# First stage: token-shift mix from two scaled parts, gate product in PSUM, fixed PSUM banks

**Profile.** The page is one execution under the profiler, slowest core; times in us unless marked ns, Lnnn a source line. Parts: engine busy times, 40 slices in busy tenths (PEclk is TensorE's granted clock), DMA queues, the critical chain, the costliest instruction groups (busy, mean ns, idle before and its releaser), DMA issues.

```text
span 3567.2 us, 81840 instructions
## 1 busy us (share of the span) xinstructions
PE 3432.6 (96%) x29136; PEld 1792.5 (50%) x29136; DVE 3284.9 (92%) x6290; ACT 2626.5 (74%) x4874; POOL 676.7 (19%) x383
## 2 busy tenths in 40 slices
PE   7999799999999999999999999999999998999996
PEld 5666444444444444444444444444444445878785
DVE  8999699999999999999999999999999974778785
ACT  2333258888888888888888888888888885555653
POOL 6889500000000000000000000000000002455554
PEclk9999779999999999999999999999999999999998
DMA  4444601121111122111111211111121120112110
GB/s 144 135 135 123 148 3 24 31 34 24 24 24 24 24 33 33 24 23 25 23 24 30 36 23 24 25 24 24 31 35 24 24 63 29 53 55 72 49 60 24
DMA packets 92139, 159.12 MB, mean 45 GB/s; under 512 B 18624, under 2 KB 54944, under 8 KB 85344
## 3 DMA queue, kind: packets, MB, share of 16 engines
q1 hardware_dynamic: 91744, 153.86, 19.5%
HBM read 93.01 MB, written 60.82 MB: 43 GB/s over the span
## 4 chain that ended last, share of the span: by engine, by line
PE 73%; issue 7%; POOL 6%; DVE 4%; ACT 3%; POOLq 3%; DVEq 2%; DMA 1%; SPq 0%; ACTq 0%
PE psum L718 31%; PE psum L696 21%; PE psum L705 19%; POOLq L1378 3%; POOL parts L1383 1%; POOL r_cos L1379 1%; POOL r_sin L1377 1%; PE psum L633 1%; POOL x_in L1387 1%; DVE psum L1273 1%; DVE stats L1214 1%; ACT xn L944 1%; ACT z L944 1%; DVEq L1212 1%; DVEq L1306 1%
## 5 line engine op out<-in xcount | busy, mean ns | idle before, releaser
L1151 DVE TENSOR_REDUCE max_part<-psum 128x1 f32<-128x512 f32 x4096 | 2469.3, 679 | 26.8 <-PE psum L696 26.8
L923 ACT ACTIVATE probs<-psum 128x512 f32<-128x512 f32 x4096 | 2154.2, 597 | 329.4 <-PE psum L705 325.4
L696 PE MATMUL psum<-k_stk,q_stk 48*128 48x512 f32 x4096 | 1494.3, 456 | 33.4 <-DMA k_stk<-scratch_k 21.7
L705 PE MATMUL psum<-q_stk,k_stk 50*128 50x512 f32 x4096 | 1461.0, 451 | 2.3 <-ACT probs L923 2.3
L718 PE MATMUL psum<-probs,v_head 128*32 128x340 f32 (+3 forms) x16384 | 1209.6, 390 | 0.1
L696 PEld LDWEIGHTS psum<-k_stk,q_stk 48*128 48x128 f32 x4096 | 659.9, 187 | 566.3 <-issue 415.5
L705 PEld LDWEIGHTS psum<-q_stk,k_stk 50*128 50x128 f32 x4096 | 651.3, 185 | 436.5 <-ACT probs L923 388.1
L718 PEld LDWEIGHTS psum<-probs,v_head 128*32 128x32 f32 x16384 | 376.8, 108 | 463.9 <-issue 441.6
L1417 POOL COPY v_head<-v_all 128x512 f32 (+1 forms) x32 | 19.7, 616 | 2340.1 <-ACT o_head L851 2340.1
L851 ACT ACTIVATE parts<-r_cos 128x512 fp32r<-128x512 f32 x64 | 40.1, 626 | 248.2 <-POOL r_cos L1379 248.2
L1005 ACT ACTIVATE q<-psum,col 128x512 f32<-128x512 f32 x64 | 44.2, 690 | 134.5 <-PE psum L633 134.5
(11 more groups left out here) (153 smaller groups left out, 3308.8 us busy)
## 6 DMA issues: line engine op xcount, KB each, us to landing
q_stk<-scratch_q SPq DMA_DIRECT2D x192, 128.0 KB, 4.3
k_stk<-scratch_k SPq DMA_DIRECT2D x192, 128.0 KB, 7.7
scratch_q<-parts SPq DMA_DIRECT2D x32, 512.0 KB, 3.6
scratch_k<-parts SPq DMA_DIRECT2D x32, 512.0 KB, 4.1
scratch_o<-o_head SPq DMA_DIRECT2D x256, 34.0 KB
x_in<-in_x SPq DMA_DIRECT2D x16, 512.0 KB, 3.9
scratch_x<-x_in SPq DMA_DIRECT2D x16, 512.0 KB, 2.9
a_raw<-scratch_o SPq DMA_DIRECT2D x32, 256.0 KB
```

The lines of the kernel that those rows point to most:

```text
L696: mm(psum[:, NST + n % NMX, :], q_stk[buffer(u)][rows, q0:q0 + P].bitcast(F32R), k_stk[buffer(u)][rows, k0:k0 + 512].bitcast(F32R), start= ...
L705: mm(psum[:, n % NST, :], k_stk[buffer(j)][rows, kt * P:(kt + 1) * P].bitcast(F32R), q_stk[buffer(j)][rows, q0:q0 + 512].bitcast(F32R), st ...
L923: nc.scalar.activation(probs[kt % NP][:, c * 512:(c + 1) * 512], psum[:, n % NST, :], ACT.Exp, scale=HD ** -0.5).then_inc(st_free[n % NST], 1)
L1151: v.tensor_reduce(max_part[g_off % 3][:, row, chunk:chunk + 1], psum[:, NST + n % NMX, :], AX.X, ALU.max)\
```

**Starting point.**

| what | before |
|---|---|
| time, median of 3 (range) | 3568.89 us (3564.14 to 3577.78) |
| the profiled execution: its time, its span | 3569.04 us, 3567.2 us |
| busy over the span: TensorE, VectorE, ScalarE, GpSimd | 3432.6, 3284.9, 2626.5, 676.7 us |
| first stage: last GpSimd low part starts | 396.80 us |
| second stage: first TensorE product starts | 415.82 us |
| starts of two neighbouring bias adds on GpSimd (one each step) | 213.88 and 237.51 us |
| TensorE's product of queries and keys in that step starts | 206.6 us (its successor 230.24 us) |

**Computes.**

```python
xn = layernorm(x)                                   # x is 4 x 2048 x 256, float32
x_prev = concatenate([zeros, xn[:, :-1, :]], axis=1)
xr = mu_r * xn + (1.0 - mu_r) * x_prev
xk = mu_k * xn + (1.0 - mu_k) * x_prev
r = sigmoid(xr @ W_r.T)
k_act = square(relu(xk @ W_k.T))
ffn = r * (k_act @ W_v.T)
x = x + attention(xn) + ffn                         # attention: rotary, 16 heads of 16, output bias b_out
# a second layer (linear attention and a small feed-forward) follows
```

**Patch.** The difference on GpSimd goes. The mix is x_mix = mu * now + (1 - mu) * before. ScalarE writes (1 - mu) * before to x_mix from the transposed copy in SBUF (four passes of 128x512 in a step, `scale_before`), between the square and the high part 1. VectorE then adds mu * now, with `now` read from the PSUM banks of the transposes; these banks are now released by VectorE after the mix, no longer by ScalarE after the copy. The gate's product with the feed-forward is written back to its PSUM bank, and the sum with x reads it there; the bank is released after the sum. The items of a step have fixed banks in place of the ring of seven.

```diff
+        bank1 = {"qk": (4, 2, 3, 0), "v": (1, 4), "fk": (2, 3), "r": (4, 2), "fv": (0, 1), "t": (5, 6)}
-        ring1 = Ring([0] * NRING, lambda x, k: k % NRING, ...
+        ring1 = Ring([0] * NRING, lambda x, k: bank1[x[0]][x[2]], ...
...
# ScalarE
-                    copy(xn_t[p][:, ct, 1:CH + 1], banks.arrived(item)).then_inc(banks.free(item), 1)
+                    copy(xn_t[p][:, ct, 1:CH + 1], banks.arrived(item))
...
+            def scale_before(turn, c):
+                act.wait_ge(xnt_ready, turn * NC + (c + 1 + OPEN))
+                for which in (1, 0):
+                    for ct in range(DT):
+                        last = nc.scalar.activation(x_mix[c % 2][:, which, ct, :], xn_t[c % 2][:, ct, 0:CH], ACT.Identity,
+                                                    scale=mu_rest[:, which, ct:ct + 1])
+                last.then_inc(before_ready, 1)
...
                 nc.scalar.activation(k_act[:, :, :], k_act[:, :, :], ACT.Square).then_inc(kact_ready, 1)
+                if there(segment, c + 1):
+                    scale_before(turn, c + 1)
                 split_hi(1)
...
# VectorE
-                dve.wait_ge(dif_ready, turn * NC + (c + 1))
+                dve.wait_ge(before_ready, turn * NC + (c + 1))
                 for which in (1, 0):
                     for ct in range(DT):
-                        last = v.scalar_tensor_tensor(x_mix[p][:, which, ct, :], x_dif[:, ct, :], mu[:, which, ct:ct + 1],
-                                                      xn_t[p][:, ct, 0:CH], ALU.mult, ALU.add)
-                last.then_inc(mix_ready, 1)
+                        item, dst = ("t", c, ct), x_mix[p][:, which, ct, :]
+                        last = v.scalar_tensor_tensor(dst, banks.arrived(item), mu[:, which, ct:ct + 1], dst, ALU.mult, ALU.add)
+                        if which == 0:
+                            last.then_inc(banks.free(item), 1)
+                dve.drain().then_inc(mix_ready, 1)
...
                 for pair in range(2):
+                    fv = banks.arrived(("fv", c, pair))
+                    v.scalar_tensor_tensor(fv, r_gate[pair][:, :], 1.0, fv, ALU.add, ALU.mult)
+                dve.drain()
+                for pair in range(2):
                     item = ("fv", c, pair)
-                    v.scalar_tensor_tensor(r_gate[pair][:, :], r_gate[pair][:, :], 1.0, banks.arrived(item),
-                                           ALU.add, ALU.mult).then_inc(banks.free(item), 1)
-                for pair in range(2):
                     dst = x_in[c][:, 2 * pair:2 * pair + 2, :].rearrange("p t d -> p (t d)")
-                    banks.was_read(("fv", c, pair))
-                    last = v.scalar_tensor_tensor(dst, r_gate[pair][:, :], 0.5, dst, ALU.mult, ALU.add)
-                last.then_inc(x1_ready, 1)
+                    v.scalar_tensor_tensor(dst, banks.arrived(item), 0.5, dst, ALU.mult, ALU.add).then_inc(banks.free(item), 1)
+                dve.drain().then_inc(x1_ready, 1)
...
# GpSimd
-                g_.tensor_tensor(x_dif[:, :, :], now, before, ALU.subtract).then_inc(dif_ready, 1)
```

More of the change, by code:

```diff
@@ L88, in build @@
         x_mix = [sb(f"x_mix{p}", [P, 2, DT, CH]) for p in range(2)]
-        x_dif = sb("x_dif", [P, DT, CH])
+        mu_rest = sb("mu_rest", [P, 2, DT])
         r_cos = [sb(f"r_cos{j}", [P, CH]) for j in range(4)]
@@ L188, in build @@
         x_loaded, x_stored = sems("x_loaded", NC), sems("x_stored", NC)
-        xn_ready, xnt_ready, dif_ready, mix_ready = (
-            sem("xn_ready"), sem("xnt_ready"), sem("dif_ready"), sem("mix_ready"))
+        xn_ready, xnt_ready, before_ready, mix_ready = (
+            sem("xn_ready"), sem("xnt_ready"), sem("before_ready"), sem("mix_ready"))
+        rest_ready = sem("rest_ready")
         bias_added, x1_ready = sem("bias_added"), sem("x1_ready")
@@ L260, in build @@
         SEG1 = {"head": [], "loop": [0, 1, 2, 3], "tail": [0, 1, 2, 3]}
-        ring1 = Ring([0] * NRING, lambda x, k: k % NRING, [("t", 0, 0), ("t", 0, 1)], sum((step1(c, True) for c in SEG1["loop"]), []),
+        bank1 = {"qk": (4, 2, 3, 0), "v": (1, 4), "fk": (2, 3), "r": (4, 2), "fv": (0, 1), "t": (5, 6)}
+        ring1 = Ring([0] * NRING, lambda x, k: bank1[x[0]][x[2]], [("t", 0, 0), ("t", 0, 1)], sum((step1(c, True) for c in SEG1["loop"]), []),
                      sum((step1(c, c < 3) for c in SEG1["tail"]), []), TURNS)
@@ L867, in evacuate_t @@
                 act.drain().then_inc(xnt_ready, 1)
+            def scale_before(turn, c):
[5 more added lines that the diff above has]
+                last.then_inc(before_ready, 1)
             evacuate_t(Banks(act, ring1, "head", 0), 0, 0)
+            act.wait_ge(rest_ready, 1)
+            scale_before(0, 0)
             def step(segment, turn, c):
@@ L1090, in norm, with mix @@
                 normalise(x_in[c % NC], xn[c % 2], stats1, mv1, nt1, EPS1).then_inc(xn_ready, 1)
-            def mix(turn, c):
+            def mix(banks, turn, c):
                 p = c % 2
-                dve.wait_ge(dif_ready, turn * NC + (c + 1))
+                dve.wait_ge(before_ready, turn * NC + (c + 1))
                 for which in (1, 0):
                     for ct in range(DT):
-                        last = v.scalar_tensor_tensor(x_mix[p][:, which, ct, :], x_dif[:, ct, :], mu[:, which, ct:ct + 1],
-                                                      xn_t[p][:, ct, 0:CH], ALU.mult, ALU.add)
-                last.then_inc(mix_ready, 1)
+                        item, dst = ("t", c, ct), x_mix[p][:, which, ct, :]
[3 more added lines that the diff above has]
+                dve.drain().then_inc(mix_ready, 1)
             norm(0, 0)
@@ L1104, in _ @@
             dve.wait_ge(consts_in, 6 * 16)
-            mix(0, 0)
+            v.tensor_scalar(mu_rest[:, :, :], mu[:, :, :], -1.0, 1.0, ALU.mult, ALU.add).then_inc(rest_ready, 1)
+            mix(Banks(dve, ring1, "head", 0), 0, 0)
             dve.wait_ge(tables_in, 3 * 16)
@@ L1126, in step @@
                 if there(segment, c + 1):
-                    mix(turn, c + 1)
+                    mix(banks, turn, c + 1)
                 dve.wait_ge(gate_ready, turn * NC + (c + 1))
@@ L1358, in _ @@
             g_ = nc.gpsimd
[L1360 to L1365, removed]
-                g_.tensor_tensor(x_dif[:, :, :], now, before, ALU.subtract).then_inc(dif_ready, 1)
-            difference(0, 0)
             pool.wait_ge(tables_in, 3 * 16)
@@ L1391, in step @@
                 low(0)
-                if there(segment, c + 1):
-                    difference(turn, c + 1)
                 rotate(2)
```

**After the run.** Faster: a run takes 0.79% less time than it did.

The changed kernel takes 3542.82 us (median of 4 runs, 3540.90 to 3545.34) against 3571.35 us for the kernel before on the same chip (3564.14 to 3577.78): a ratio of 0.9921, 95% interval 0.9900 to 0.9942. That is faster by 0.8%, 28.5 us.

What follows compares the result with a forecast made beforehand. The prediction took a GpSimd-VectorE loop to set the first-stage step before, TensorE after; 15 steps x 1.4 = 21 us plus about 2 us at the stage's end gave 3569 - 23 = 3546 us, 8 times in 10 between 3535 and 3560.

Steps and rivals of the forecast that it cites:

- a closed loop over GpSimd and VectorE: First stage: gate's product waits for the last high part, next rotation for the sum with x, TensorE for the rotation; step 23.6 us.
- an operation with one operand in PSUM costs 0.68 us: VectorE's mix (4 x 1.65 us) and sum (2 x 2.0 us) would fall to this cost, about 6.4 us less a step.
- The scaled passes on ScalarE: Four added passes a step in the first stage, about 0.6 us each, 2.4 us, on an engine a third busy.
- The strongest rival: First-stage chain from scaled passes to feed-forward's banks, about 21.5 us; if hops cost 2.5 us more, 3577 us; no separate chance.
- its idle time is 1.4 us a step, and that is all there is to win: TensorE in the first stage would set the step with unchanged work; idle (140 - 131.7) / 5.92 steps bounds the gain.
- the end of the first stage: About 2 us to be won there, where GpSimd's lag behind TensorE shrinks.
- 15 steps of 1.4 us: First stage: TensorE's idle time won back in every step, 21 us in all.
- the later stages stay as they are: Stages after the first: no change was forecast.

Runs made afterwards that it cites:

- the kernel with the added load: The changed kernel plus an unused 128x1024 subtraction of two constant tables on GpSimd, at the old difference's place; 3541.37 us, ratio 0.9910 to the kernel before.

**Why the prediction was right, and where it was too small.**

The measured 3542.8 us lies 3 us under the predicted 3546 us.

**What set the step.** The prediction named a closed loop over GpSimd and VectorE, with the gate's product waiting for the last high part and the next rotation standing behind the sum with x. This was right. One lap (two sums 4.10, rotation on VectorE 1.41, GpSimd's rotations with two low parts and the difference 16.09, high part 0.83, gate's product 1.20 us) adds up to 23.63 us, the step of the kernel before, and each engine on it was waiting for the one ahead. TensorE was not the limit: in one step it ran at half its clock for some 3 us and fell 1.7 us behind, and GpSimd's next step came no later. VectorE's own list was a limit too, only 0.4 us a step under the loop: that is all that it waited for the gate. With GpSimd's difference nearly left out the step fell to 22.17 us and VectorE waited for nobody. Its mixes and sums took 1.2 us less a step there, so that run alone does not tell the loop from VectorE's list; the 0.4 us does.

**The main cause.** The gain comes from the sum with x reading PSUM. With the gate's part alone put into the kernel before, the step went from 23.65 to 21.54 us and the time to 3538.6 us, all of the change's gain (3542.8 us). On that loop the stretch from the start of the two sums to the next rotation fell from 4.10 to 1.56 us, against 0.17 us more for the gate's product with its drain (1.20 to 1.37 us). The mix, the scaled passes and the fixed banks without the gate's part reached only 22.08 us and 3554.3 us; the fixed banks alone 23.62 us. So the two halves' gains, 2.11 and 1.57 us a step, do not add up: at 21.54 us TensorE's own work takes over. The prediction took both halves together and did not see that one was enough.

**The cost of the new forms.** It was taken that an operation with one operand in PSUM costs 0.68 us. The sum took 0.686 us and the mix 0.745 us, so VectorE lost 4 x 0.96 + 2 x 1.34 = 6.5 us of operations a step, where 6.4 was said. The scaled passes on ScalarE were taken as 0.6 us each and took 0.708 us each, 2.55 us for four that overlap a little.

**The end on the other side.** The strongest rival was a chain from the scaled passes over GpSimd's low part 1 to the feed-forward's bank, sized at 21.5 us against TensorE's 22. It is there: GpSimd waits 2.82 us in a step for high part 1, and VectorE 2.59 us for the gate. But the release came in time for the products, and TensorE never stood still (70.00 busy of 70.00 us). It came with little to spare: in each step a weight load for the fourth query-key item waited up to 0.4 us for the sum with x. With the gate's part alone put into the kernel before, no such wait is listed and the step is the same (21.54 against 21.55 us), so it cost nothing.

**The term that was mis-sized.** It is "its idle time is 1.4 us a step, and that is all there is to win", said of TensorE. The step fell by 2.10 us. The 1.4 us came from TensorE's busy time in two windows of the kernel before, 131.7 of 140 us, and two things made it too small. One is the stretch at a granted clock of 0.50 around 198 us: a product of 592 ns took 1061 ns there, all of it busy time, and the next step, where TensorE was late, shows no wait for a bank. In the 70 us from 270 us on, at full clock throughout, TensorE was busy for 65.05 us, which is 1.67 us of idle time a step. The other is that busy time covers the first part of each wait. From the first transpose to the first product behind it there were 2.88 us in a step of the kernel before (358.75 to 361.63 us, of which 1.63 us shown as idle) and 0.87 us after (205.51 to 206.38 us): 2.01 us longer, of which 0.38 us do not show. The kernel with fixed banks alone fits this: the same work in the same 23.6 us step, but one wait a step in place of two, and 1.84 us of idle time (10.89 us of 140). Starts tell it better than idle time.

**The end of the stage and what follows.** About 2 us was forecast for the end of the first stage. From the last bias add to the first product of the second stage it took 36.68 us before and 34.46 after, 2.2 us less; the start of the stage lost 0.7 us. So the second stage began 30.9 us earlier: 14 x 2.10 = 29.4, plus 2.2, less 0.7. The forecast had 15 steps of 1.4 us, 21 us. That the later stages stay as they are held for their work, not to the microsecond. In the two profiled executions they took 3151.4 and 3156.0 us, and the six experiments, which do not touch them, lie between 3153.9 and 3159.4 us. The 4.6 us given back is no more than this spread, though the kernel before, at 3151.4 us, lies under all the others; the cause stays open. So that the time came within 3 us is luck in part: the steps brought 8.4 us more than forecast, and 4.6 and 0.7 us of it were lost again in places for which nothing was forecast.

**The port.** Why the same operation is three times as long with its first operand in SBUF is seen beside GpSimd. In the kernel before, two sums took 4.18 us while GpSimd ran a low part and the bias add. In the last step the first of the two took 1.07 us, beside the end of a low part, and the second 0.68 us, while GpSimd only cleared memory (shortest, median and longest in ns, then the clearing):

```profile
L1138 DVE SCALAR_TENSOR_TENSOR x_in<-r_gate,x_in x2: 679/872/1066, 398.8 to 399.8; 128x512 f32<-128x512 f32 x2
...
399.43 3.63 POOL L1403 MEMSET k_stk<- 32x2048 f32 x2
```

GpSimd pays too: its low part took 1.72 us beside the mix and 1.27 us otherwise, its bias add 2.79 us beside the sum and 2.36 us after the change. The Trainium skill, "SBUF — State Buffer", section "Who interferes with whom", says that a VectorE instruction with two SBUF inputs contends with a GpSimd instruction that reads SBUF and not with one that only writes it, and that one with at most one SBUF input, outside the 2-port performance modes, does not contend. By that rule the sum beside the clearing runs free and the PSUM forms do too; the trace agrees in both, with 0.68 us and 0.686 us. The same page's section "SBUF: two separate sides" calls the port an exclusive lock; the numbers here do not test that part by themselves.

**What to carry to other kernels.**

Close the loop before adding up loads: follow one lap from an instruction to its next self and add the stretches. If each of its engines waits for the one ahead, that lap sets the step, and what lies on it counts first, here two sums of 2 us and not four mixes of 1.7 us. The gain ends at the next limit, so size that as well: VectorE's own list lay only 0.4 us under the lap here, and TensorE is sized by start to start under full load rather than by its idle time in windows. On VectorE, an operation on the lap with two SBUF inputs beside a busy GpSimd is the first to move to a PSUM operand; holding a PSUM bank for longer needs a look at who takes that bank next.

**What was not expected of the hardware.**

GpSimd's subtraction of 128x1024 float32 took 1.85 us from start to next start with both inputs in one tile of transposed data, one column apart (225.04 to 226.89 us), and 2.32 us with inputs from the two tables (209.07 to 211.39 us in the kernel with the added load), with the same output tile and, in the latter, no VectorE instruction with two SBUF inputs beside it. The cause stays open.

TensorE's waits are partly inside its busy time. At full clock the same work in the same step of 23.6 us shows 1.67 us of idle time a step with two waits and 1.84 us with one, while the step at which TensorE never stops is 2.10 us shorter.

TensorE's granted clock fell to 0.50 for about 3 us in the middle of the first stage of the kernel before, once in 14 steps, after waits that stand in nearly every step. Why in that one is not shown.
